# Layer 0 as one block: features of all chunks first, then a feed-forward per chunk with projection, second norm and turn inside it

## The diff under test

Both blocks become one (`layer0`). First come the transposed inputs and the features of all four chunks, with the sums over keys; the linear attention's small matrices are made while the first chunk's gate/up matmuls run. Then each chunk's feed-forward runs, and inside chunk n stand the broadcast and division of chunk n and the down matmul's end, projection, second norm and turn of chunk n-1. The projection is added into the same banks as the down matmul. Six PSUM banks form one ring of three pairs, used in program order. The feature arithmetic on the key side moves partly from GpSimd and ScalarE to VectorE, the selection's counting is done in four wider operations instead of eight, the input's high half of the token copy moves to VectorE, and the tensors get fixed addresses. The layer 1 attention computes the same in the same order, on other addresses.

```diff
-                for n in range(NCH):
-                    keys(n)
-                    for i in range(4):
-                        gate_up(n, i)
-                    if n:
-                        down(n - 1, 1)
...
-                outer_weights()
-                for n in range(NCH):
-                    broadcast(n)
-                for n in range(NCH - 1):
-                    project(n)
-                down(NCH - 1, 1)
-                project(NCH - 1)
...
+    ring = [("turn", 0), ("q", 0), ("k", 0), ("turn", 1), ("turn", 2), ("q", 1), ("k", 1), ("turn", 3), ("q", 2), ("k", 2), ("q", 3), ("k", 3)]
...
+    def pair(kind, n):
+        return 2 + 2 * (ring.index((kind, n)) % 3)
...
+            turn(0)
+            queries(0)
+            keys(0)
+            turn(1)
+            turn(2)
+            queries(1)
+            keys(1)
+            key_token_sum(0)
...
+            for n in range(1, NCH):
+                for i in range(3):
+                    gate_up(n, i)
+                down(n - 1, 1)
+                project(n - 1)
+                gate_up(n, 3)
+                gate_up(n, 4)
+                broadcast(n)
+                gate_up(n, 5)
+                gate_up(n, 6)
+                second_turn(n - 1)
+                gate_up(n, 7)
+                down(n, 0)
+
+            for n in range(3):
+                own_queries(n)
+            down(3, 1)
+            project(3)
+            for n in range(3):
+                key_fold(n)
+            second_turn(3)
+            own_queries(3)
+            key_fold(3)
...
+            def key_bias(n):
+                if n:
+                    dve.wait_ge(kf_lo, n)
+                    dve.wait_ge(ksum_rdy, 2 * n)
...
+            def count(g):
...
+                nc.vector.tensor_tensor(cnt[:, 0:2, :], win[:, 1:4:2, :], win[:, 2:5:2, :], ALU.add).then_inc(cnt_rdy, 1)
+                nc.vector.tensor_tensor(cnt[:, 2:4, :], win[:, 1:3, :], win[:, 3:5, :], ALU.add).then_inc(cnt_rdy, 1)
+                dve.wait_ge(cnt_rdy, g * 4 + 2)
+                nc.vector.tensor_tensor(cnt[:, 0:4:3, :], cnt[:, 0:4:3, :], win[:, 0:6:5, :], ALU.add).then_inc(cnt_rdy, 1)
+                nc.vector.tensor_tensor(cnt[:, 1:3, :], cnt[:, 1:3, :], win[:, 0:6:5, :], ALU.subtract).then_inc(cnt_rdy, 1)
...
+            for n in range(1, NCH):
+                member(n, 0)
+                count(2 * n - 1)
+                member(n, 1)
+                keep(2 * n - 1)
+                kept_lo(2 * n - 1)
+                member(n, 2)
+                member(n, 3)
+                compare(2 * n)
+                second_sums(n - 1)
+                count(2 * n)
+                member(n, 4)
+                second_scale(n - 1)
+                divide(n)
+                keep(2 * n)
+                member(n, 5)
+                kept_lo(2 * n)
+                member(n, 6)
+                second_input_lo(n - 1)
+                member(n, 7)
+                compare(2 * n + 1)
```

More of the change, by code:

```diff
@@ L1 @@
+import math
 from contextlib import ExitStack
@@ L70, with addresses @@
 PARTS = ((0, 0), (0, 1), (1, 0))
+STAGES = 3
+STAGE = 1024
+QW = W0_COLS // 4
+SBUF_START, SBUF_END = 16512, 229344
+def addresses():
+    at, a = {}, SBUF_START
+    for name, kb in (("w0h", 32), ("w0l", 32), ("xTh", 16), ("xTl", 16), ("acc", 16), ("qkh", 32), ("qkl", 32), ("o32", 2), ("cst", 4),
+                     ("stg", 12), ("resid", 2), ("ident", 0.5), ("xoh", 2), ("xol", 2), ("small", 0)):
+        at[name] = a
+        a += int(kb * 1024)
+    a = at["qkh"]
+    for name, kb in (("hsh", 8), ("hsl", 8), ("hh0", 8), ("hh1", 8), ("qp", 16), ("ab", 8), ("sg", 4), ("cnt", 4), ("win", 6)):
+        at[name] = a
+        a += kb * 1024
+    at["xn"], at["ks"], at["mnk"], at["pr"] = at["hh1"], at["cnt"], at["win"], at["acc"]
+    return at
+AT = addresses()
 def build(nc, d, ctab, out):
@@ L104, in layer0 @@
[L104 to L124, removed]
@@ new lines, in attention_and_outputs @@
+    small = run_of(nc, [AT["small"]])
+    qp = nc.alloc_sbuf_tensor_at("pr", [P, KT, T], F32, offset=AT["pr"])
+    czb = small("czb", [P, P], BF16)
+    idb = small("idb", [P, P], BF16)
+    mx = small("mx", [P, 2, 3], F32)
+    nb = small("nb", [P, 2, 2], F32)
+    rs = small("rs", [P, N, 3], F32)
+    ri = small("ri", [P, count], F32)
+    o32, cst = [nc.alloc_sbuf_tensor_at(n, s, F32, offset=AT[n]) for n, s in (("o32", [P, 2, D]), ("cst", [P, CSLOTS, OWN]))]
+    perm = small("perm", [P, P], F32)
@@ new lines, in attention_and_outputs @@
+    cT = small("cT", [P, OWN], F32)
+    bv = small("bv", [P, NH], F32)
+    bo1 = small("bo1", [P, D], F32)
+    wg = small("wg", [P, KT, E], F32)
+    wgh = small("wgh", [P, KT, E], FR)
+    wgl = small("wgl", [P, KT, E], FR)
+    cb = small("cb", [P, MT, E + 1], F32)
+    tie = small("tie", [P, E, E], F32)
+    lg, ex, sc, mk, rk = [small(n, [P, MT, E], F32) for n in ("lg", "ex", "sc", "mk", "rk")]
+    m1 = small("m1", [P, MT], F32)
+    gm, keep = [small(n, [P, MT, G], F32) for n in ("gm", "keep")]
@@ new lines, in attention_and_outputs @@
+    starts = [q * QW + k * UW for q in (2, 1, 0, 3) for k in range(2)]
+    ring = [[w[:, o:o + UW] for o in starts] for w in (wh, wl)]
+    oT, o, xo, hp = (qkh, qkl), (oh, ol), (xoh, xol), (hh, hl)
+    w_in = [sem(f"o_w_in{k}") for k in range(2 * STAGED)]
+    cw_in = [sem(f"o_cw_in{k}") for k in range(CSLOTS)]
+    (perm_in, yt_rdy, b_in, xo_rdy, w_hi, w_lo, wg_hi, wg_lo, lg_ps, mx_set, rex_rdy, r_v, cb_rdy, cT_set, cT_ps, cT_rdy, ct_out,
+     v_ps, o_hi, o_lo, wo_ps, u_ps, sg_rdy, h_rdy, hc_rdy, h_hi, h_lo, dn_ps, bo_add, y_rdy, stored) = [sem("o_" + s) for s in (
+         "perm_in yt_rdy b_in xo_rdy w_hi w_lo wg_hi wg_lo lg_ps mx_set rex_rdy r_v cb_rdy cT_set cT_ps cT_rdy ct_out "
+         "v_ps o_hi o_lo wo_ps u_ps sg_rdy h_rdy hc_rdy h_hi h_lo dn_ps bo_add y_rdy stored").split()]
@@ new lines, in slot, with loads, staged, split_at @@
+    def slot(k):
+        return k % STAGED if k < 2 * NW else (3, 4, 5, 2, 0, 1)[(k - 2 * NW) % (2 * STAGED)]
+    def loads(k):
+        return sum(slot(x) == slot(k) for x in range(k + 1))
+    def staged(k):
+        s, n = slot(k), WC if k < 2 * NW else UW
+        return estg[:, s, 0:n] if s < STAGED else more[:, s - STAGED, :]
+    def split_at(k):
+        if k < NW:
+            a = (2 * QW if k < EARLY else QW) + k % EARLY * WC
+            return wh[:, a:a + WC], wl[:, a:a + WC]
+        if k < 2 * NW:
+            a = (k - NW) // EARLY * 3 * QW + (k - NW) % EARLY * WC
+            return wh[:, a:a + WC], wl[:, a:a + WC]
+        u = (k - 2 * NW) % RING
+        return ring[0][u], ring[1][u]
@@ new lines, in owners, with combine_loads, head_bank, bank @@
+    def owners(u):
+        cuts = [0] + [x - u * P for x in range(INTER1, E * INTER1 + 1, INTER1) if 0 < x - u * P < P] + [P]
+        return [(min((u * P + a) // INTER1, E), a, b) for a, b in zip(cuts, cuts[1:])]
+    def combine_loads(u):
+        return sum(len(owners(x)) for x in range(u % CSLOTS, u + 1, CSLOTS))
+    def head_bank(h):
+        return h % HBANKS
+    def bank(u):
+        return u % HBANKS
+    def flat(a, b):
+        return ps[:, 0:TC, :].rearrange("p a b -> p (a b)")[:, a:b]
@@ new lines, in exps, with turned, token_tile, place @@
+    def exps(i, end):
+        return cumx[i] + sum(a < end for _, a, _ in PIECES[i])
+    def turned(c):
+        return 4 + c % 2
+    def token_tile(t):
+        return (t // (NT // 2)) * 3 * QW + t % (NT // 2) * D
+    def place(x, j, g):
+        return x[:, :, j, g * P:(g + 1) * P]
+    with nc.Block() as block:
+        @block.sync
+        def _(sp):
+            sp.dma_start(wg[:], d["wg"]).then_inc(b_in, 16)
+            sp.dma_start(bv[:], d["bv1"]).then_inc(b_in, 16)
+            sp.dma_start(bo1[:], d["bo1"].partition_broadcast(P)).then_inc(b_in, 16)
+            sp.dma_start(perm[:], d["perm"]).then_inc(perm_in, 16)
+            sp.dma_start(tie[:].rearrange("p a b -> p (a b)"), d["tie"].partition_broadcast(P)).then_inc(b_in, 16)
+            def weights_in(k):
+                earlier = [x for x in range(k) if slot(x) == slot(k)]
+                if earlier:
+                    sp.wait_ge(w_hi, earlier[-1] + 1)
+                    sp.wait_ge(w_lo, earlier[-1] + 1)
+                elif slot(k) >= STAGED:
+                    sp.wait_ge(pT_ps, N * TC)
+                src = (d["wv"][:, k * WC:(k + 1) * WC] if k < NW else d["wo1"][:, (k - NW) * WC:(k - NW + 1) * WC] if k < 2 * NW
+                       else d["wexp"][:, k - 2 * NW, :])
+                sp.dma_start(staged(k), src).then_inc(w_in[slot(k)], 16)
+            def combine_in(u):
+                if u >= CSLOTS:
+                    sp.wait_ge(hc_rdy, u - CSLOTS + 1)
+                for e, a, b in owners(u):
+                    sp.dma_start(cst[a:b, u % CSLOTS, :], ctab[e].partition_broadcast(b - a)).then_inc(cw_in[u % CSLOTS], 16)
+            for k in range(2 * NW + AHEAD):
+                weights_in(k)
```

(193 more changed lines are left out.)

2547 lines of the change are left out of this document (1112 added, 1435 removed).

## What the kernel has to compute

```python
xn = layernorm(x)                                  # x: 2048 tokens x 256
q, k, v = xn @ q_w.T + q_b, xn @ k_w.T + k_b, xn @ v_w.T + v_b          # 16 heads of 16
qp, kp = elu(q) + 1, elu(k) + 1                    # the features
kv = einsum('bhsd,bhde', kp, v); z = qp . kp.sum(tokens)                # linear attention
attn = (qp @ kv) / (z + 1e-6) @ o_w.T + o_b
h = silu(xn @ w_gate) * (xn @ w_up)                # 256 -> 1024
ffn = keep_two_largest_of_four(h) @ w_down
x = x + attn + ffn
xn = layernorm(x)                                  # then layer 1: softmax attention (16 heads of 128) and an MoE on xn
```

## Baseline

| | |
|---|---|
| time, median of 2 runs | 658.02 us (654.42 to 661.62) |
| the profiled execution: its own time / span of its slowest core | 655.38 us / 653.6 us |
| busy share of the span: PE, DVE, ACT, POOL | 87%, 63%, 47%, 29% |
| granted TensorE clock, cores 0 to 7 | 0.930, 0.932, 0.953, 0.946, 0.953, 0.953, 0.928, 0.930 |
| 26 to 130 us: PE, DVE, POOL busy | 85.3, 79.1, 44.8 us of 104 |
| 185 to 240 us: PE, DVE, POOL busy | 47.6, 45.5, 19.7 us of 55 |
| 240 to 260 us: PE, DVE, POOL busy; clock | 13.4, 19.9, 11.7 us of 20; 0.72 |
| 260 to 300 us: PE, DVE, POOL busy; clock | 31.6, 24.2, 18.1 us of 40; 0.88 |
| 300 to 540 us (mostly the softmax attention): PE busy | 236.8 us of 240 |

### One profiled run, no edit

One profiled execution on the slowest core, in us unless ns is written; L12 is line 12 of the kernel. 1 busy time (PEld: TensorE's weight loads), 2 busy tenths in 40 slices (PEclk: granted clock), 3 DMA queues, 4 the chain that ended last, 5 costly groups with the idle time before them and its releaser, 6 DMA issues.

```text
span 653.6 us, 9692 instructions; the slowest of 8 cores (646.8 to 653.6 us)
## 1 busy us (share of the span) xinstructions
PE 570.6 (87%) x3702; PEld 512.8 (78%) x3702; DVE 411.1 (63%) x703; ACT 309.6 (47%) x570; POOL 189.6 (29%) x92
## 2 busy tenths in 40 slices
PE   3692998899799686868999999999999999968886
PEld 2582987788688566857799899899999999968886
DVE  3469589778868789576543345443345535448996
ACT  2464472473464233567545444444444354634553
POOL 1156437028027026264201100000000000756772
PEclk9696999899899797979999999999999999979999
DMA  8520000000000000310301100000000000649751
GB/s 172 145 94 17 1 1 0 1 2 0 2 0 1 1 1 1 125 41 2 119 1 33 32 2 1 1 1 2 2 1 1 1 2 1 194 81 252 202 152 42
DMA packets 15456, 28.20 MB, mean 43 GB/s; under 512 B 2465, under 2 KB 9266, under 8 KB 15410
## 3 DMA queue, kind: packets, MB, share of 16 engines
q1 hardware_dynamic: 15410, 27.58, 15.2%
HBM read 27.03 MB, written 0.28 MB: 42 GB/s over the span
## 4 chain that ended last, share of the span: by engine, by line
PE 37%; DVE 6%; issue 3%; ACT 2%; DMA 2%; POOL 1%; SPq 1%; DVEq 0%; ACTq 0%; POOLq 0%
PE ps L1428 15%; PE ps L1401 15%; PE ps L1418 5%; DVE qp L1857 3%; ACT w0h L1612 2%; DMA cst<-ctab 1%; PE ps L1436 1%; DVE qp L1852 1%; DMA estg<-in_wo 1%; POOL w0l L1703 1%; PE ps L1469 1%; SPq L1360 0%; ACT qp L1622 0%; PE ps L1408 0%; DVE qp L1794 0%
## 5 line engine op out<-in xcount | busy, mean ns | idle before, releaser
L1710 DVE TENSOR_REDUCE mx<-ps 128x1 f32<-128x1024 f32 (+7 forms) x48 | 42.5, 910 | 110.5 <-PE ps L1401 104.9
L1703 POOL TENSOR_TENSOR w0l<-estg,w0h 128x768 fp32r<-128x768 f32 (+1 forms) x19 | 39.3, 2077 | 244.9 <-ACT w0h L1612 244.9
L1428 PE MATMUL ps<-w0h 128*128 128x256 f32 x272 | 78.2, 287 | 0.0
L1428 PE MATMUL ps<-w0h,w0l 128*128 128x256 f32 x272 | 76.9, 283 | 0.0
L1428 PE MATMUL ps<-w0l,w0h 128*128 128x256 f32 x272 | 76.9, 283 | 0.0
L302 PE MATMUL ps<-xh,w0h 128*128 128x512 f32 x128 | 53.2, 416 | 19.9 <-DVE hh L718 15.0
L1585 ACT ACTIVATE w0h<-ps 128x512 fp32r<-128x512 f32 x68 | 37.1, 596 | 62.0 <-PE ps L1418 62.0
L1401 PE MATMUL ps<-xTh,qkh 128*128 128x512 f32 (+2 forms) x158 | 61.5, 389 | 0.4 <-PEq L976 0.4
L1578 ACT ACTIVATE qp<-ps,nb 128x1024 f32<-128x1024 f32 (+7 forms) x48 | 41.1, 864 | 40.5 <-DVE nb L1720 33.6
L1401 PE MATMUL ps<-xTh,qkl 128*128 128x512 f32 (+2 forms) x158 | 57.6, 365 | 0.0
L1401 PE MATMUL ps<-xTl,qkh 128*128 128x512 f32 (+2 forms) x158 | 57.4, 363 | 0.0
(11 more groups left out here) (284 smaller groups left out, 1658.3 us busy)
## 6 DMA issues: line engine op xcount, KB each, us to landing
qp<-in_wexp SPq DMA_DIRECT2D x13, 384.0 KB, 5.4
estg<-in_wexp SPq DMA_DIRECT2D x12, 384.0 KB, 4.9
qp<-in_w SPq DMA_DIRECT2D x7, 512.0 KB, 3.8
qp<-in_wk SPq DMA_DIRECT2D x4, 512.0 KB, 6.5
estg<-in_wv SPq DMA_DIRECT2D x4, 512.0 KB, 6.5
estg<-in_wo SPq DMA_DIRECT2D x4, 512.0 KB, 4.1
acc<-in_x SPq DMA_DIRECT2D x3, 512.0 KB, 11.7
cst<-ctab SPq DMA_DIRECT2D x11, 128.0 KB, 4.4
```

Of the source, the lines that this page charges most:

```text
L1428: e = nc.tensor.matmul(ps[:, 6 + u % 2, 0:D], pt[a][:, t, :], xn[b][:, t - at, :], start=t == at and k == 0, stop=t == at + j and k == 2)
L1703: nc.gpsimd.tensor_tensor(b, staged(k), a.bitcast(F32), ALU.subtract).then_inc(w_lo, 1)
L1710: nc.vector.tensor_reduce(mx[:, i % 2, x:x + 1], flat(a, b), AX.X, ALU.max).then_inc(mx_rdy, 1)
```

## Timing with the edit

New time over old: 1.0353, so slower.

The changed kernel takes 679.59 us (678.2 to 681.17, 11 runs); the kernel before took 659.69 us in the same comparison. The ratio is 1.0353, 95% interval 1.0312 to 1.0393: slower by 3.5%. In some executions one die is granted a lower clock than the other and the time is some per cent longer; the medians given here count such runs and the ratios leave them out, so 679.59 over 659.69 is not 1.0353. The profiled execution took 678.51 us, with a span of 676.7 us.

The account below looks back on a forecast made before the run. Layer 0 was taken as bound by VectorE and chains between engines, not TensorE's sum. Tail -31, start +45, chunks -24 gave -10, with about 2 us for the block boundary: 646 us, 8 times in 10 between 626 and 664.

Parts of the forecast that it names:

- block boundary: Between the two blocks that become one: its removal was forecast to win about 2 us.
- The tail moved into the chunks: Layer 0 behind the last gate product: 52 us instead of 83 to the last low half of folded keys, 31 us won.
- the last selection: Behind the last product: compare, count, keep and low halves, 16 us; down matmul's end through fold of chunk 3 adds 36 us.
- No product before all features stand: Start of layer 0: the first product starts near 78 us instead of 33, 45 us lost.
- one key buffer with a loop of about 13 us: Feature stage: key bias n+1 waits for the low half and the sums of n on GpSimd, about 13 us per loop.
- 45 us a chunk: Chunks of layer 0: each takes 45 us instead of about 51, 173 us for 3.85 chunks, 24 us won.
- The parts of the argument: VectorE per chunk: selection and products 38 us, norm, division and turn add 5 where 8 stood; GpSimd competes less.
- The other side: Chunks stay at 51 us as the pair ring alternates TensorE and VectorE: 670 us; slower by over 2% got 0.14.

## Review

### Why the prediction was wrong

Forecast were 646 us: from 658 us, 31 us won behind the last chunk, 45 us lost ahead of the first, 24 us won inside the chunks, and 2 us won by the block boundary that falls away. Measured were 679.59 us, a ratio of 1.0353 (1.0312 to 1.0393).

- **The tail moved into the chunks: right.** Between the last gate product and the last low half of the folded keys lay 82.6 us before and 52.1 us after: 30.5 us won where 31 were forecast. The 52.1 us are 14.7 for the last selection and 37.4 behind it where 16 and 36 were forecast. The block boundary lies inside this piece and was not measured by itself.
- **No product before all features stand: right.** The first gate product starts at 81.1 instead of 33.3 us, forecast was 78. That this stage stands in series was seen when a second key buffer, tried with unit 3 ahead, made it 4.9 us longer: layer 0 ended 5.5 us later and the kernel 3.65 us. The reason given for its length, one key buffer with a loop of about 13 us, held in part: the key features of the four chunks start 13.2, 18.3 and 14.3 us apart. With the second buffer the stage did not get shorter, since two more steps of GpSimd then ran beside VectorE's norm of chunk 3 and stretched it from 3.40 to 7.39 us, and TensorE's turn waits for that norm.
- **45 us a chunk: the step that failed.** The four chunks took 199.6 us where 173 were forecast and 197.3 were needed before. The parts of the argument held: VectorE's work in a chunk fell from 42.6 to 34.6 us, mostly because GpSimd competes less. What was not done was to walk TensorE's queue inside a chunk. Each chunk has eight gate/up units, counted from 0, and VectorE multiplies the gate and the up result of each. Between units 2 and 3 of TensorE's queue stand the last down group and the projection of the chunk before, 72 matmuls, and they start only when VectorE has handed over its low halves. The next thing in VectorE's own queue is the product of unit 3, and it waited 14.0, 13.8 and 12.8 us for it in the three chunks, 40.5 us in all. The kernel before has four units ahead of its down matmul, and VectorE waited 4.4 us for such a product in its last three chunks.
- **The other side was seen, with a wrong reason.** The forecast named a chunk that stays at 51 us and 670 us in all, because of the ring of bank pairs, and gave 0.14 to slower by over 2%. TensorE did wait for pairs too, 13.1 us in these chunks and 6.3 us with unit 3 ahead. But these waits came after VectorE had been kept waiting; during VectorE's long waits TensorE was inside the 72 matmuls, which use no pair of the ring. It was the order of the queue.

**The main cause of the measured outcome** is that order. With unit 3 moved ahead of the 72 matmuls, and nothing else, the kernel took 651.37 us where the changed kernel took 676.25 us on the same chip: 24.9 us less, ratios to the kernel before of 0.9907 and 1.0287. A chunk fell from 53 to 44 us with the same matmuls and the same work on VectorE, and TensorE's clock in it rose from 0.90 to 1.00. So without this order the change is a gain of 0.9%: the features first cost 48 us, the tail gives back 28 (82.6 against 54.6 us), and the lighter chunks 30 (197.3 against 167.5); the last stage takes 3.5 of that back.

The clock has a part in these 24.9 us. On a chip with a high clock the twelve matmuls of unit 3 were run once more ahead of the 72 and the result thrown away, so that TensorE had less of a pause and the order stayed: VectorE still waited 11.27 us in each of the three chunks, and the kernel took 668.39 us, against 648.66 us with unit 3 moved ahead. Both were granted 0.95 to 0.96 on average there, so 19.7 us is what the order costs with the clock nearly equal. On a chip with a lower clock the same spare matmuls made the kernel 4.2 us faster than without them (675.51 for 679.69): that is about what the pause costs in clock.

The chip has a part too. The profiled executions of the changed kernel show 0.81 through most of 60 to 227 us on two occasions, with medians of 679.59 and 679.69 us, and not on a third chip, with 676.25 us; the ratios to the kernel before are 1.0353, 1.0344 and 1.0287. The kernel with unit 3 ahead was run on no chip that showed 0.81 in layer 0, so what the order costs there is not shown. The forecast had no term for the clock.

The Trainium skill, "TensorE: Matmul & The Clock Gate", section "Seeing it yourself", tells of a third state at 13/16 of the clock, a peak-current limiter of a whole die that is in force once three cores of it run dense matmuls. The 0.81 rows agree in the number, and in the profiled execution of the changed kernel all eight cores had it. They don't agree on when: in the same execution the softmax attention, 220 us in which TensorE of all eight cores is busy almost without a gap, ran at 1.00, and in the profile from the third chip the state never came. Nor do they agree on the die: in the profiled execution of the kernel before, cores 0, 1, 6 and 7 were granted 0.81 in 590 to 640 us and cores 2 to 5 were granted 1.00, so pairs of cores had it and no whole die. What calls it up here is open.

Also open is the last piece, from the end of layer 0 to the end, for which the forecast had no term: 343.9 us after, 340.4 before, and 343.9 again in the kernel with unit 3 ahead. The attention is not it, its scores span 219.5 us in both; the difference lies behind them, 123.2 against 119.7 us. The clock is not it either: the changed kernel took 123.3 us there at 1.00, 0.94, 1.00 and 0.99 in four windows on the third chip. The traces show one wait that grew. For the DMA that loads the expert weights VectorE waited 4.4 us in the kernel before and 7.9 to 10.5 us in four profiles of the changed kernel, two of them with unit 3 ahead. No run changed that wait, so it is a suspect and not a cause.

### What to carry to other kernels

When work of one stage is woven into another, write down each engine's queue for one period and ask at every cross-engine wait what stands ahead of the awaited instruction; a sum of busy times per chunk finds the floor, not the period. A late piece, such as the end of a down matmul, belongs behind the next unit that another engine is hungry for, not ahead of it. And a stage that must be complete before the main loop starts is paid for almost in full: hold its length against what the moved tail returns before looking at the loop.

### What the runs showed of the hardware

- TensorE was granted three values in layer 0: 0.5 (the level of 1.2 GHz), 1.00 (2.4 GHz) and 0.81. 256-column matmuls start 0.213, 0.119 and 0.133 us apart in them. One stretch that is mostly at 0.81 (its mean is 0.77, as short stretches at 0.5 lie in it) and the attention at 1.00, in the changed kernel:

```profile
60.00:227.00 167.00, 146.51 (x714) 124.72 (x713) 103.44 (x145) 67.49 (x107) 50.31 (x23) 0.77 0.06 19
...
334.00:554.00 220.00, 220.00 (x1538) 200.86 (x1539) 98.67 (x217) 99.96 (x220) 8.43 (x7) 1.00 0.05 15
```

- The means of VectorE's groups hid two populations. The narrow counting operation of the kernel before has a mean of 997 ns, but this spread (minimum/median/maximum), and four of them take 1.42 us while GpSimd is still, where four take 5.81 us beside two GpSimd operations:

```profile
L735 DVE TENSOR_TENSOR cnt<-win x32: 410/418/2626, 50.7 to 246.5; 128x512 bf16<-128x512 bf16 x32
...
83.42 1.42 DVE L735 TENSOR_TENSOR cnt<-win 128x512 bf16<-128x512 bf16 x4
84.77 1.42 DVE L738 TENSOR_TENSOR cnt<-cnt,win 128x512 bf16<-128x512 bf16 x4
...
208.31 5.81 DVE L735 TENSOR_TENSOR cnt<-win 128x512 bf16<-128x512 bf16 x4
...
208.36 2.61 POOL L655 TENSOR_TENSOR qp<-qp,rel 128x1024 f32<-128x1024 f32 x1
210.93 2.57 POOL L661 TENSOR_TENSOR acc<-acc,bo 128x1024 f32<-128x1024 f32 x1
```

Undisturbed, the eight narrow operations of one group of the selection take 2.84 us (two times 1.42) and the four wide ones of the changed kernel 2.76 us (four times 0.69). So of the 23.6 us by which counting became shorter over eight groups, the wider form gives under 1 us, an estimate from these rows. The rest goes, by the same estimate, to GpSimd, whose busy time in a chunk fell from 17.7 to 5.4 us. The Trainium skill, "SBUF — State Buffer", section "Who interferes with whom", says that a VectorE instruction with two inputs in SBUF contends with a GpSimd instruction that reads SBUF, and that `tensor_scalar` can take the shared ports too; the 2626 ns here agree, and so does VectorE's norm of one chunk, a `tensor_scalar` that took 1.38 us with GpSimd still and 7.39 us beside GpSimd operations.
- An idle pause can cost more than the work that fills it: 36 matmuls thrown away made the kernel 4.2 us faster.
- The granted clock differed between pairs of cores of one die (cores 0 to 3, cores 4 to 7). In one execution of the changed kernel cores 0 and 1 had 0.911 each, 2 and 3 had 0.885 and 0.891, 4 and 5 had 0.938 and 0.937, 6 and 7 had 0.889 and 0.892.
